# Keys from centred rows, three PSUM uses moved, and two pairs of exponentials between the last maxima

## The diff under test

Keys and queries are now the product of the centred rows with the key weights, and a VectorE operation scales them by each row's inverse length as it reads them from PSUM; ScalarE's four copies of them are gone. The first layer's projected rows, the first row spreads and two small products sit in other banks. The masks, the value pieces and the units of the first layer come in another order; of the small matmuls between the spread of the largest score and the first unit there are 7 instead of 4. Two of the four groups' maxima are split by VectorE instead of GpSimd. The first two pairs of exponentials stand between the last maxima. The lists of ScalarE, VectorE and TensorE are otherwise reordered.

```diff
         def wh(al, g):
-            bank = (MISC, TR, SRC, 3)[g] if al == 0 else MISC
+            bank = (MISC, TR, WH, SRC)[g] if al == 0 else MISC
             return psum[:, bank, 0:GT * (F + 2)].rearrange("p (t f) -> p t f", f=F + 2)
...
         def first_row_bank(g):
-            return psum[:, (WH, 0, 1, WH)[g], :]
+            return psum[:, g % 2, :]
...
         def later_columns(al):
-            return psum[:, WH, 2 * al:2 * al + 2]
+            return psum[:, MISC, 400 + 2 * al:400 + 2 * al + 2]
 
         def lengths_bank():
-            return psum[:, WH, 8:8 + NL - 1]
+            return psum[:, MISC, 408:408 + NL - 1]
...
+        MAX_BY_DVE = (2, 3)
...
 
+            ks = k_stack[:, tiles(g), 0:STACK].rearrange("p t (a c e) -> p t a c e", a=3, c=3)
+            qs = q_stack[:, tiles(g), 0:STACK].rearrange("p t (a c e) -> p t a c e", a=3, c=3)
             for a in range(3):
                 if a > 0:
                     engine.wait_ge(step, n)
                 engine.tensor_copy(kq_part[:, a], kq[:, a]).then_inc(step, 1)
                 n += 1
+                engine.wait_ge(step, n)
                 if a < 2:
-                    engine.wait_ge(step, n)
                     engine.tensor_tensor(kq[:, a + 1], kq[:, a], kq_part[:, a], ALU.subtract).then_inc(step, 1)
                     n += 1
-            engine.wait_ge(step, n)
-            ks = k_stack[:, tiles(g), 0:STACK].rearrange("p t (a c e) -> p t a c e", a=3, c=3)
-            qs = q_stack[:, tiles(g), 0:STACK].rearrange("p t (a c e) -> p t a c e", a=3, c=3)
-            for a in range(3):
                 engine.tensor_copy(ks[:, :, a, :, :], kq_part[:, a, :, 0:E].unsqueeze(2).to_broadcast([PART, GT, 3, E]))
                 last = engine.tensor_copy(qs[:, :, :, a, :],
                                           kq_part[:, a, :, E:2 * E].unsqueeze(2).to_broadcast([PART, GT, 3, E]))
...
-        def max_parts_pool(pool, g):
-
-            rows = tiles(g)
-            pool.wait_ge(mx_up, g + 1)
+        def max_parts(engine, g, step):
+
+            rows, first = tiles(g), 5 * parts_before(g)
+            engine.wait_ge(mx_up, g + 1)
             for a in range(3):
                 if a:
-                    pool.wait_ge(m_step, 5 * g + 2 * a)
-                pool.tensor_copy(k_stack[:, rows, STACK + a], mx[:, a, rows]).then_inc(m_step, 1)
+                    engine.wait_ge(step, first + 2 * a)
+                engine.tensor_copy(k_stack[:, rows, STACK + a], mx[:, a, rows]).then_inc(step, 1)
                 if a < 2:
-                    pool.wait_ge(m_step, 5 * g + 2 * a + 1)
-                    pool.tensor_tensor(mx[:, a + 1, rows], mx[:, a, rows], k_stack[:, rows, STACK + a],
-                                       ALU.subtract).then_inc(m_step, 1)
+                    engine.wait_ge(step, first + 2 * a + 1)
+                    engine.tensor_tensor(mx[:, a + 1, rows], mx[:, a, rows], k_stack[:, rows, STACK + a],
+                                         ALU.subtract).then_inc(step, 1)
...
             bounds_pool(pool)
-            masks_pool(pool, 0, 8, 12)
+            masks_pool(pool, 0, 8, 16)
             length_norm_pool(pool, 0)
-            masks_pool(pool, 0, 12, 13)
+            length_norm_pool(pool, 1)
             split_rows(pool, 0)
-            masks_pool(pool, 0, 13, 16)
-            length_norm_pool(pool, 1)
+            length_norm_pool(pool, 2)
             split_rows(pool, 1)
-            length_norm_pool(pool, 2)
             split_rows(pool, 2)
             length_norm_pool(pool, 3)
             split_rows(pool, 3)
-            max_parts_pool(pool, 0)
-            max_parts_pool(pool, 1)
-            max_parts_pool(pool, 2)
-            max_parts_pool(pool, 3)
+            max_parts(pool, 0, m_step)
+            max_parts(pool, 1, m_step)
...
-        def keys_act(act, g):
-
-            act.wait_ge(kq_done, g + 1)
-            if g > 0:
-                act.wait_ge(stacks_ready, g)
-            act.activation(kq[:, 0], keys_bank(), ACT.Copy).then_inc(kq_read, 1)
...
-        MIXED = 0
+        MIXED = 2
...
             first_scales_act(act)
-            signs_act(act, 0, 1, 4)
             spread_act(act, 0, 2)
             spread_act(act, 0, 3)
-            signs_act(act, 0, 4, 13)
+            signs_act(act, 0, 1, 5)
+            hide_act(act, 1)
+            signs_act(act, 0, 5, 16)
+            hide_act(act, 3)
             exp_act(act, 0, 0)
-            signs_act(act, 0, 13, 16)
-            hide_act(act, 1)
+            hide_act(act, 5)
+            exp_act(act, 0, 1)
+            hide_act(act, 7)
+            hide_act(act, 9)
             turned_act(act, turn_at("h", 0), 0)
-            hide_act(act, 3)
-            keys_act(act, 0)
...
                 max_act(act, n)
             turned_max_act(act, 0)
-            for n in range(27, 32):
-                max_act(act, n)
+            max_act(act, 28)
+            max_act(act, 29)
+            exp_pair_act(act, 0)
             turned_max_act(act, 1)
-            exp_pair_act(act, 0)
+            exp_pair_act(act, 1)
+            max_act(act, 30)
+            max_act(act, 31)
+            part_pair_act(act, 1)
+            exp_pair_act(act, 2)
             turned_max_act(act, 2)
-            exp_pair_act(act, 1)
-            exp_pair_act(act, 2)
-            part_pair_act(act, 1)
             exp_pair_act(act, 3)
+            exp_pair_act(act, 4)
             part_pair_act(act, 3)
+            exp_pair_act(act, 5)
+            part_pair_act(act, 5)
             turned_max_act(act, 3)
...
+        def scaled_keys_dve(dve, g):
+
+            b = norm_at(0, g) % 2
+            dve.wait_ge(kq_done, g + 1)
+            dve.wait_ge(length_ready, g + 1)
+            if g > 0:
+                dve.wait_ge(stacks_ready, g)
+            dve.scalar_tensor_tensor(out=kq[:, 0], in0=keys_bank(), scalar=float(F) ** -0.5,
+                                     in1=rstd[:, b, 1, :].unsqueeze(2).to_broadcast([PART, GT, 2 * E]),
+                                     op0=ALU.mult, op1=ALU.mult).then_inc(kq_read, 1)
...
             masks_dve(dve, 0, 0, 1)
+            values_in_pieces(dve, 0, 0, 0)
             second_dve(dve, 0, 0, 1)
-            values_in_pieces(dve, 0, 0, 0)
-            hide_dve(dve, 0)
             values_in_pieces(dve, 0, 0, 1)
             values_in_pieces(dve, 0, 1, 0)
+            last_piece(dve, 0, 0)
             values_in_pieces(dve, 0, 2, 0)
             values_in_pieces(dve, 0, 3, 0)
-            masks_dve(dve, 0, 1, 3)
-            second_dve(dve, 0, 1, 3)
-            last_piece(dve, 0, 0)
+            values_in_pieces(dve, 0, 1, 1)
+            masks_dve(dve, 0, 1, 2)
+            last_piece(dve, 0, 1)
+            second_dve(dve, 0, 1, 2)
+            masks_dve(dve, 0, 2, 3)
+            values_in_pieces(dve, 0, 2, 1)
+            second_dve(dve, 0, 2, 3)
+            last_piece(dve, 0, 2)
+            values_in_pieces(dve, 0, 3, 1)
             masks_dve(dve, 0, 3, 4)
-            hide_dve(dve, 2)
+            last_piece(dve, 0, 3)
             second_dve(dve, 0, 3, 4)
             later_weights_dve(dve)
-            values_in_pieces(dve, 0, 1, 1)
-            values_in_pieces(dve, 0, 2, 1)
-            last_piece(dve, 0, 1)
+            masks_dve(dve, 0, 4, 5)
+            hide_dve(dve, 0)
...
+            max_dve(dve, 29)
+            max_parts(dve, 2, m_step_dve)
+            part_pair_dve(dve, 0)
+            rest_pair_dve(dve, 0)
+            max_dve(dve, 30)
+            max_dve(dve, 31)
             join_max_dve(dve, 3)
-            part_pair_dve(dve, 0)
+            rest_pair_dve(dve, 1)
             turned_max_dve(dve, 3)
-            rest_pair_dve(dve, 0)
+            part_pair_dve(dve, 2)
             lower_max_dve(dve, 3)
-            part_pair_dve(dve, 2)
-            for n in range(1, 4):
+            rest_pair_dve(dve, 2)
+            max_parts(dve, 3, m_step_dve)
...
             pe.wait_ge(xT_loaded[g // 2], 16)
-            if g == NG - 1:
-                pe.wait_ge(row_ready, 1)
+            if g > 1:
+                pe.wait_ge(row_ready, g - 1)
...
         def turn_h_pe(pe, g):
 
+            b = norm_at(0, g) % 2
             if g > 0:
                 pe.wait_ge(kq_read, g)
-            else:
-                pe.wait_ge(wnorm_ready, 1)
-            turn_pe(pe, turn_at("h", g), y, g, hn_ready, g + 1)
+                pe.wait_ge(xT_ready, g)
+            pe.wait_ge(centered_ready, g + 1)
+            for q in range(GP):
+                two = h[:, b, 2 * q:2 * q + 2, :].rearrange("p t f -> p (t f)")
+                last = pe.transpose(turn_bank()[:, q * PART:(q + 1) * PART], two, ident[:, :])
+            last.then_inc(tr_done, 1)
...
-                        pe.wait_ge((row_ready, scaled_ready, scaled_ready)[p], (3, NG, NG - 1)[p])
+                        pe.wait_ge((row_ready, dmax_ready, scaled_ready)[p], (NG, 1, NG)[p])
...
-            stay_warm_pe(pe, 4)
-            unit_pe(pe, 0, (1,), 0)
```

(176 more changed lines are left out.)

182 lines of the change are left out of this document (81 added, 101 removed).

## The program it belongs to

```python
def _L0_gnn_ref(inputs, adj, W, a):
    Wh = inputs @ W
    e = (Wh @ a_src)[:, None] + (Wh @ a_dst)[None, :]
    e = jnp.where(e > 0, e, ALPHA * e)
    attention = jax.nn.softmax(jnp.where(adj > 0, e, NEG_BIG), axis=1)
    return jax.nn.elu(attention @ Wh)
...
def _L1_gnn_ref(h, adj, w_k, w_q):
    h = h - h.mean(axis=-1, keepdims=True)
    h = h / jnp.maximum(jnp.linalg.norm(h, axis=-1, keepdims=True), EPS)
    k = h @ w_k
    q = h @ w_q
    scores = k @ q.T / jnp.sqrt(jnp.float32(EMB))
    a_att = jax.nn.softmax(scores, axis=-1)
    a = adj.astype(jnp.float32) * a_att
    a = a / a.sum(axis=-1, keepdims=True)
    result = a
    for i in range(2, K_TAYLOR):
        a = a @ a
        fact = fact * i
        result = result + a / fact
    return result @ h
...
x = _layernorm(x + _L0_gnn_ref(x, adj, L0_gnn_W, L0_gnn_a), axis=-1)
x = _layernorm(x + _L1_gnn_ref(x, adj, L1_gnn_w_k, L1_gnn_w_q), axis=-1)
x = _layernorm(x + _L2_gnn_ref(x, adj, L2_gnn_W, L2_gnn_a), axis=-1)
x = _layernorm(x + _L3_gnn_ref(x, adj, L3_gnn_W, L3_gnn_a), axis=-1)
```

## The kernel as it stood

| | |
|---|---|
| median of 3 runs | 363.72 us |
| the profiled execution's own time | 363.13 us |
| its span in the trace | 361.3 us |
| TensorE busy | 339.6 us, 94% |
| VectorE busy | 277.0 us, 77% |
| ScalarE busy | 229.9 us, 64% |
| GpSimd busy | 90.2 us, 25% |
| mean granted TensorE clock | 0.979 of full |

### Profiler output for the unedited kernel

The page is one execution under the profiler, slowest core; times in us unless marked ns, Lnnn a source line. Parts: engine busy times, 40 slices in busy tenths (PEclk is TensorE's granted clock), DMA queues, the critical chain, the costliest instruction groups (busy, mean ns, idle before and its releaser), DMA issues.

```text
span 361.3 us, 9792 instructions
## 1 busy us (share of the span) xinstructions
PE 339.6 (94%) x4062; PEld 298.6 (83%) x4062; DVE 277.0 (77%) x663; ACT 229.9 (64%) x290; POOL 90.2 (25%) x116
## 2 busy tenths in 40 slices
PE   8399999999988999999999999999999999999991
PEld 5289999944435677779999999999999999899991
DVE  2988999898988899995553232357979979979995
ACT  4999799399998899880000000026989849899630
POOL 8425392622233000000000000122103523203432
PEclk9859999999999999999999999999999999999997
DMA  8999920000000000000000000000000000000001
GB/s 143 106 149 107 107 23 2 3 1 2 0 1 2 2 3 0 2 2 2 4 3 2 2 4 2 2 2 4 0 2 3 2 3 2 0 2 3 2 29 31
DMA packets 5835, 6.81 MB, mean 19 GB/s; under 512 B 416, under 2 KB 5280, under 8 KB 5792
## 3 DMA queue, kind: packets, MB, share of 16 engines
q0 software_dynamic: 4352, 4.20, 12.5%
q1 hardware_dynamic: 1296, 1.73, 1.4%
q10 hardware_dynamic: 144, 0.26, 0.2%
HBM read 18.24 MB, written 0.52 MB: 52 GB/s over the span
## 4 chain that ended last, share of the span: by engine, by line
PE 56%; DVE 17%; ACT 15%; issue 7%; POOL 3%; POOLq 0%; ACTq 0%; DVEq 0%
PE psum L1872 22%; PE psum L1648 14%; ACT prob L571 8%; PE psum L1848 8%; ACT prob L677 4%; PE psum L1881 4%; PE psum L1880 3%; DVE prob L1112 2%; DVE prob L980 2%; DVE prob L1130 2%; DVE y L1165 1%; DVE prob L1121 1%; DVE stats L883 1%; POOL rstd L421 1%; PE psum L1521 1%
## 5 line engine op out<-in xcount | busy, mean ns | idle before, releaser
L1648 PE MATMUL psum<-prob 128*128 128x195 bf16 x1536 | 142.6, 252 | 7.0 <-DVE prob L462 6.0
L1648 PEld LDWEIGHTS psum<-prob 128*128 128x128 fp8e4 x1536 | 136.7, 97 | 9.1 <-issue 6.5
L571 ACT ACTIVATE prob<-r_row,sd 128x1024 int8<-128x1024 f32 x96 | 101.6, 1136 | 0.2
L1872 PE MATMUL psum<-val,prob 128*128 128x128 f16 x1536 | 87.3, 218 | 0.0
L1872 PEld LDWEIGHTS psum<-val,prob 128*128 128x128 f16 x1536 | 86.6, 97 | 0.1
L523 ACT ACTIVATE xT<-psum 128x256 f32<-128x256 f32 x12 | 4.5, 378 | 80.4 <-PE psum L1550 80.4
L1880 PE MATMUL psum<-adj,hide 128*128 128x512 fp8e4 x128 | 48.5, 379 | 1.5 <-ACT xT L689 0.6
L1881 PE MATMUL psum<-r_row 72*128 72x512 bf16 (+1 forms) x128 | 48.6, 380 | 0.0
L419 POOL TENSOR_SCALAR v<-mv 128x4 f32<-128x4 f32 (+1 forms) x13 | 5.4, 419 | 159.4 <-DVE mv L890 159.4
L941 DVE TENSOR_REDUCE e<-psum 128x256 f32<-128x512 f32 x12 | 8.3, 691 | 43.6 <-PE psum L1872 43.6
L1112 DVE TENSOR_TENSOR prob<-prob,adj 128x512 int32<-128x512 int32 x48 | 34.3, 721 | 5.0 <-ACT prob L571 4.7
(11 more groups left out here) (124 smaller groups left out, 369.9 us busy)
## 6 DMA issues: line engine op xcount, KB each, us to landing
adj<-adj_t POOLq DMA_DIRECT2D x16, 256.0 KB, 22.2
x<-x_rows SPq DMA_DIRECT2D x1, 512.0 KB, 6.8
out_rows<-x SPq DMA_DIRECT2D x3, 128.0 KB, 1.8
wts<-weights SPq DMA_DIRECT2D x1, 278.0 KB, 3.8
xT<-x_turned ACTq DMA_DIRECT2D x1, 256.0 KB, 3.3
xT<-x_turned SPq DMA_DIRECT2D x1, 256.0 KB, 3.5
wts<-weights SPq DMA_DIRECT2D x1, 131.0 KB, 3.1
out_rows<-x SPq DMA_DIRECT2D x2, 64.0 KB, 1.7
```

The lines of the kernel that those rows point to most:

```text
L571: act.activation(signs[:, gs, jt, :], r_row[:, gs, :], ACT.Sign, bias=sd[:, al, jt, 1:2]).then_inc(signs_ready, 1)
L1648: last = pe.matmul(pair_sums(n)[:, t, m, :], mask[m][:, g, jt, i * PART:(i + 1) * PART], upper[al][:, jt, m].rearrange("p k f -> p (k f)") ...
L1872: last = pe.matmul(product_sums(k, q), prob16[:, g, jt, a, q * PART:(q + 1) * PART], val16[:, (n + 1) % 2, jt, 0:HALF], start=(q == 0 and ...
```

## Forecast, written ahead of the run

The prediction took TensorE to bound the kernel nearly everywhere from the first unit on, with gains in its waits and low clock before the second layer's products: 4 + 2 = 6 us, giving 357.7 us, range 353.5 to 361.8.

## Timing with the edit

The kernel now needs 1.0% less time.

The kernel after takes 359.83 us, the median of 4 runs (359.26 to 359.99), against 363.51 us for the kernel before beside it (4 runs). The ratio is 0.9896 with a 95% interval of 0.9877 to 0.9915: 3.7 us faster. The profiled execution took 359.99 us, its span is 357.8 us (before: 361.3).

The account below looks back on a forecast made before the run.

Parts of the forecast that it names:

- The first unit starts 3 to 4 us earlier: Start of TensorE's units: last value piece no longer behind one flip and masks, 3.3 us, so 3 to 4 us earlier.
- The clock stays up over the shorter wait: TensorE after its 6.03 us wait: seven small matmuls and a shorter wait may hold the clock, up to 3.5 us more.
- 4 us for the first layer after the limits of what feeds it: First layer: earlier start and clock arrive only partly, as signs and a busy VectorE limit TensorE; 4 us in all.
- ScalarE's signs: First layer: signs at 1.05 us each, two to a unit, whose rate TensorE soon meets at about 2.2 us for three pairs.
- 2 us between maxima and exponentials: Before the exponentials: splits on VectorE and pairs 0 and 1 between the last maxima take away about 2 us of waits.
- What is won before the products reaches the end undiminished: After the maxima: TensorE is dense, so an earlier start reaches the kernel's end undiminished.
- VectorE delays the keys and turns the gain into a loss: First layer's end: VectorE's added scaling and splits delay keys and last maxima, giving 365.5 us; slower had chance 0.12.

## Review

### Why the prediction was right, and where it was not

The forecast was 357.7 us with a range of 353.5 to 361.8; measured were 359.83 us. The direction was right and the time lies in the range; the gain was 3.7 us where about 6 were forecast.

**The main cause of the measured outcome.** Two thirds of the gain (2.4 of 3.5 us in the traces) stand when ScalarE copies the second maximum, at 69.90 instead of 72.28 us, and most of that hangs on the new order of the engines' lists with the banks moved for it. In them VectorE reduces two finished pairs at 54.97 and 56.52 us, ahead of the first group's keys; in the old lists, behind them, no sooner than 58.2 us. This is found by exclusion, as no run changed the lists alone. In the old lists the other parts hardly moved the second maximum: 71.91 us with the full clock alone, 72.17 us with the full clock, the new keys and the first stack and maximum moved. In the new lists it stayed early without them: 70.32 us with keys from the unit rows, and 70.84 us with the first unit at 18.14 us and a lower clock, where the same start at the full clock gave 70.03 us. So 2.0 and 1.4 of the 2.4 us remained. By the medians the lower clock cost 1.8 us and the old keys at most 1.8 us.

The last third, 1.1 us between the second maximum and the end of the first products, needs the new place of the first two pairs of exponentials and the new keys: the stretch took 92.82 us in the kernel after, 94.07 us with these exponentials put back behind all maxima (360.91 us in all), 93.75 us with the old keys (361.60 us), and 93.91 us before the change.

**The first unit starts 3 to 4 us earlier.** Right: 14.45 instead of 18.40 us. That this is itself worth something was wrong. With the first unit of the kernel after held back to 18.40 us by more small matmuls, at the full clock, it took 360.10 us, only 0.3 us more, and the second maximum came 0.13 us later. With the last value piece put first in the kernel before, the unit started 1.8 us earlier but lost 1.3 of them again to a longer low clock, and the second maximum came where it had been, at 72.33 us.

**The clock stays up over the shorter wait.** Right: the granted clock from 18 to 27 us was 1.00 instead of 0.58. A shorter wait was not enough for it, as with an idle wait of 3.25 us in the old lists the clock fell to 0.50; in the kernel after, the seven small matmuls leave only 0.23 us idle before the first unit. Its worth was overestimated where it stood alone: with the wait filled and nothing else changed, TensorE ran nearly 4 us ahead, then waited for masks, pair reductions and the first stack, and the kernel took 362.84 us, 0.5 us less. The Trainium skill, "TensorE: Matmul & The Clock Gate", section "What's actually happening", says that the clock is at half rate by default and that activity releases it; the run with the filled wait agrees (1.00 where an idle wait of 6.03 us had left 0.58).

**4 us for the first layer after the limits of what feeds it.** This is the term that was mis-sized: it measured 2.4 us. The limit was looked for in ScalarE's signs, and those did run without a gap. What came last was the adjacency from memory: VectorE waited 2.9 us for it between 26 and 50 us, and the chain of waits lies on that transfer until 43.7 us. After it the chain lies mostly on VectorE until 55.9 us, and then on TensorE's last units. Nothing in the change shortens the transfer, so an earlier TensorE met it. Two VectorE operations on this chain, an addition and a residual, took 1.39 and 1.50 us beside GpSimd's masks where 0.43 and 0.42 us are usual; the forecast has no term for that. By these rows it is up to 2 us, an estimate, as no run removed it. Of nearly 8 us given to TensorE (4 of start; 3.8 of clock, 0.42 of the 9 us from 18 to 27 us) the last unit ended 4.0 us earlier, at 67.02 instead of 70.99 us; 1.3 of those are a stack and a maximum (0.45 and 0.88 us) that now come behind the units.

**2 us between maxima and exponentials.** Right in mechanism, too large: the waits for the split maxima, 0.89 and 1.57 us, and one of 0.59 us for ScalarE shrank to 0.18 and 0.30 us, but TensorE now waits 1.19 us for the third group's stack, ahead of which ScalarE's list has five maxima. Net the stretch is 1.1 us shorter.

**What is won before the products reaches the end undiminished.** Right: 3.47 us where the first products end, 3.5 us at the end of the span.

**VectorE delays the keys and turns the gain into a loss.** Not in this form: the second group's key stack was turned at 68.09 instead of 69.67 us. But VectorE is where the traces show the gain of the first layer to be decided. With the old lists, the full clock, the new keys and the first stack and maximum moved made 363.11 us, no gain at all, and the moved stack and maximum without the new keys made 364.86 us, with TensorE waiting 1.40 us for one of VectorE's reductions.

What stays open: neither the lists as a whole nor VectorE's by itself were changed alone, so their share is what the other runs leave over; a full stretch at the low clock in the kernel after was not had, as it came back sooner there; and the 1.8 us that this run lost by the medians are only 0.8 us in its trace.

### What to carry to other kernels

When the engine that bounds a stage waits once at its start, look at how far behind it the next bound lies before counting the wait as won: here 3.8 us of TensorE time, won back by the full clock, were worth 0.5 us in the old lists, and 4 us of earlier start were worth 0.3 us in the new ones. Filling a wait with small matmuls costs one line and measures what the clock is worth. In hand-ordered lists a part has no worth of its own: three of them cost 1.1 to 2.1 us each when undone singly, and the clock or the early value piece, set singly into the old lists, brought 0.5 us. And a time alone does not tell where a part acts: putting the old keys back cost 1.8 us, but by the trace only 0.42 us of it stood when the second maximum was copied.

### What the runs showed of the hardware

**VectorE's operations tripled beside GpSimd's masks.** Additions and residuals of 128x256 or 128x260 floats mostly took 0.41 to 0.43 us, and three between 44 and 52 us of the kernel after took 1.39, 1.49 and 1.50 us. There, GpSimd's timeline and then VectorE's:

```profile
44.52 1.40 POOL L462 TENSOR_TENSOR prob<-adj,prob 128x512 int32<-128x512 int32 x1 [0.67 <-DVE prob L1114]
```

```profile
44.36 0.43 DVE L1146 SCALAR_TENSOR_TENSOR prob<-c,prob 128x260 f32<-128x260 f32 x1
44.82 1.39 DVE L1149 TENSOR_TENSOR prob<-prob 128x260 f32<-128x260 f32 x1
46.24 0.18 DVE L1151 RECIPROCAL rinv<-prob 128x4 f32<-128x4 f32 x1
```

The slow one starts 0.30 us after GpSimd's mask and ends 0.29 us behind it, as if it had stood still until then; L1146, which had begun before the mask, took its usual 0.43 us. The Trainium skill, "SBUF — State Buffer", section "Who interferes with whom", says that a VectorE instruction with two inputs in SBUF contends with a GpSimd instruction that reads SBUF. The rows agree for L1149, which has both. Each such meeting costs about 1 us on the engine behind which the first layer now queues, 3.1 us for the three; in the kernel before no operation of this size was slowed so, but the small ones of the first group's key split were (1.18 to 1.25 us instead of about 0.2).

**The length of the wait did not tell how long the clock stayed down.** The kernel before, TensorE idle for 6.03 us up to 18.40 us:

```profile
9.00:18.00 9.00, 2.93 (x13) 1.90 (x13) 8.46 (x19) 8.68 (x13) 4.33 (x7) 0.85 1.12 105
```

The granted clock was 0.85, 0.58 and 1.00 in the three windows from 9 to 36 us. After an idle wait of only 3.25 us (last value piece first) it was 0.96, 0.50 and 0.97. After 5.00 us, in the kernel after with its first unit held behind a mask, it was 0.80, 0.83 and 1.00. Worked out with the two levels, full and half, these are 10.3, 10.3 and 6.7 us at half clock. In the second case the 0.96 stands for 0.7 us at half clock before 18 us, so that the clock fell near 17.3 us, although TensorE had been back at work since 16.57 us.
